# Loading an expert's second weight matrix in eight indirect pieces instead of four pairs

**Trace summary.** How to read it: one execution, slowest core, us unless ns; L and a number is a source line. 1 busy time by engine, 2 the same in 40 slices (tenths; PEclk the granted TensorE clock), 3 DMA queues, 4 the chain that set the end, 5 groups by cost and what they waited for, 6 DMA issues and landing times.

```text
span 1661.8 us, 26270 instructions; the slowest of 8 cores (1627.4 to 1661.8 us)
## 1 busy us (share of the span) xinstructions
PE 1502.0 (90%) x11663; PEld 797.9 (48%) x11678; DVE 590.9 (36%) x901; ACT 494.3 (30%) x603; POOL 285.3 (17%) x390
## 2 busy tenths in 40 slices
PE   3998999997899999699999699989999989987487
PEld 1554445543644545544445454464444464447233
DVE  3866578553420211421121321142011142125367
ACT  4876633333420111421110321142111042125233
POOL 2433211222200100300100210030010030011440
PEclk9999999999699999699999689979999969985699
DMA  9999903573469889748979819946988960003797
GB/s 236 278 270 283 209 21 71 98 144 77 102 127 163 167 152 166 153 115 153 166 148 165 178 41 157 179 133 126 158 173 140 168 150 26 1 26 78 192 314 229
DMA packets 55600, 246.42 MB, mean 148 GB/s; under 512 B 13502, under 2 KB 13758, under 8 KB 47552
## 3 DMA queue, kind: packets, MB, share of 16 engines
q0 software_dynamic: 25968, 163.65, 54.9%
q1 hardware_dynamic: 26928, 76.16, 13.5%
q10 hardware_dynamic: 2592, 4.94, 0.8%
HBM read 601.22 MB, written 32.51 MB: 381 GB/s over the span
## 4 chain that ended last, share of the span: by engine, by line
PE 79%; DMA 8%; DVE 4%; issue 3%; ACT 2%; POOL 2%; another core or an unknown queue 1%; SPq 0%; DVEq 0%; ACTq 0%; POOLq 0%
PE ps_all L832 29%; PE ps_all L809 27%; PE ps_all L561 16%; PE ps_all L554 4%; DMA hg<-h_scr,tok 3%; DVE mid L1332 2%; DMA xst<-x_pre 2%; PE ps_all L777 1%; DMA xst<-x_own 1%; DMA w1h<-w1d 1%; ACT xnp L885 1%; DVE ob L1371 1%; DVE moe L1362 1%; POOL hg L483 1%
## 5 line engine op out<-in xcount | busy, mean ns | idle before, releaser
L809 PE MATMUL ps_all<-hgT,w1h 128*128 128x0 bf16 x3840 | 515.3, 283 | 23.8 <-issue 10.2
L832 PE MATMUL ps_all<-mid,w2h 128*128 128x0 bf16 x3840 | 495.0, 280 | 17.5 <-issue 13.7
L809 PEld LDWEIGHTS ps_all<-hgT,w1h 128*128 128x128 bf16 x3840 | 260.4, 101 | 264.6 <-issue 23.5
L832 PEld LDWEIGHTS ps_all<-mid,w2h 128*128 128x128 bf16 x3840 | 253.1, 101 | 243.3 <-issue 17.6
L1332 DVE TENSOR_SCALAR mid<-ps_all,b1s 128x512 bf16<-128x512 f32 x240 | 173.6, 748 | 397.3 <-PE ps_all L809 345.6
L998 ACT ACTIVATE mid<-ps_all,b1s 128x512 bf16<-128x512 f32 x240 | 159.3, 687 | 426.7 <-PE ps_all L809 402.9
L1340 DVE TENSOR_SCALAR yT<-ps_all,b2s 128x512 bf16<-128x512 f32 x60 | 45.1, 751 | 467.1 <-PE ps_all L832 467.1
L1006 ACT ACTIVATE yT<-ps_all,b2s 128x512 bf16<-128x512 f32 x60 | 41.2, 687 | 421.2 <-PE ps_all L832 421.2
L528 POOL DMA_INDIRECT w2h<-w2d,widx x56 | 55.3, 988 | 476.0 <-PE ps_all L832 476.0
L523 POOL DMA_INDIRECT w1h<-w1d,widx x28 | 27.8, 993 | 468.5 <-PE ps_all L809 468.5
L1039 DVE BATCH_NORM_STATS2 bst<-xst 128x6 f32<-128x512 f32 x128 | 81.0, 675 | 36.9 <-DMA xst<-x_pre 19.9
(11 more groups left out here) (188 smaller groups left out, 1090.0 us busy)
## 6 DMA issues: line engine op xcount, KB each, us to landing
xst<-x_pre SPq DMA_DIRECT2D x48, 512.0 KB, 11.4
y_scr<-ytm SPq DMA_DIRECT2D x15, 1024.0 KB
xst<-x_own SPq DMA_DIRECT2D x16, 512.0 KB, 9.2
w1h<-w1d POOLq DMA_DIRECT2D x8, 1024.0 KB, 15.3
w2h<-w2d POOLq DMA_DIRECT2D x8, 1024.0 KB, 11.4
xe<-x_own SPq DMA_DIRECT2D x16, 512.0 KB
y_out<-ob SPq DMA_DIRECT2D x16, 512.0 KB
h_scr<-hb ACTq DMA_DIRECT2D x16, 256.0 KB, 8.4
```

The source lines that it names most:

```text
L809: ins = e.matmul(bank(4 + f % 4).shape_from_register(sr), w1h[:, f // 4, kc, (f % 4) * 128:(f % 4 + 1) * 128], hgT[:, kc, :].shape_from_re ...
L832: ins = e.matmul(bank(d % 2).shape_from_register(sr), w2h[:, d, fc, :], mid[:, fc, :].shape_from_register(sr), start=(fc == 0), stop=(fc = ...
```

**Starting point.**

- median of 3 runs: 1663.55 us (1657.47 to 1723.62)
- profiled execution: its time: 1663.65 us
- its span on the slowest core (core 1): 1661.8 us
- spans of all cores: 1627.4 to 1661.8 us
- busy: TensorE matmul / weight load: 1502.0 us (90%) / 797.9 us (48%)
- busy: VectorE / ScalarE / GpSimd: 590.9 / 494.3 / 285.3 us
- GpSimd's queue (q0): 163.65 MB, 54.9% of 16 engines' span

**Computes.**

```python
xn = _layernorm(x)
s = attn(xn)                       # q * running sum of v, layer norm, gate, Wo
h = xn @ W_in + b_in               # tokens t: 2048 on each core, width 1024
probs = softmax(t @ W_gate + b_gate)
topv, topi = top_k(probs, 2)       # two of 8 experts, shares normed to 1
mid  = relu(t @ W1[e] + b1[e])     # W1[e]: 1024 x 4096
eout = mid @ W2[e] + b2[e]         # W2[e]: 4096 x 1024
moe_out = sum over e of route[:, e] * eout
x + s * silu(moe_out @ W_out + b_out)
```

**Patch.** W2 lies in HBM in rows of 4096 elements, one for each expert, block of 128 columns and partition, where it lay in rows of 8192 for pairs of blocks. GpSimd issues eight indirect loads in a step, one after each block of the second product, where it issued four, one after each second block. Each block has its own semaphore, which the first loads use too, and TensorE waits for each block by itself. The table of row numbers has eight columns, and one small integer table (`hii`) moves to another place in SBUF to make room.

```diff
-    w2d = din("w2d", (NE * 4 * 128, 8192))
+    w2d = din("w2d", (NE * 8 * 128, 4096))
...
-    widx = rres("widx", (128, NS, 4), I32)
+    widx = rres("widx", (128, NS, 8), I32)
...
             def first_w2(d):
-                e.dma_start(out=w2h[:, d], in_=w2d[d // 2 * 128:d // 2 * 128 + 128, d % 2 * 4096:d % 2 * 4096 + 4096]).then_inc(s_w2[d], 16)
+                e.dma_start(out=w2h[:, d], in_=w2d[d * 128:d * 128 + 128, :]).then_inc(s_w2[d], 16)
...
-                for d in range(4):
-                    e.wait_ge(p_w2, 8 * i + 2 * d + 2)
-                    e.indirect_dma_start(w2h[:, 2 * d:2 * d + 2].rearrange("p a k f -> p (a k f)"), None, w2d,
+                for d in range(8):
+                    e.wait_ge(p_w2, 8 * i + d + 1)
+                    e.indirect_dma_start(w2h[:, d].rearrange("p k f -> p (k f)"), None, w2d,
                                          bass.IndirectOffsetOnAxis(ap=widx[:, i, d:d + 1], axis=0),
-                                         bounds_check=last_w, oob_is_err=False).then_inc(s_w2n[d], 16)
+                                         bounds_check=last_w, oob_is_err=False).then_inc(s_w2[d], 16)
...
-                    if i == 0:
-                        e.wait_ge(s_w2[d], 16)
-                    elif d % 2 == 0:
-                        e.wait_ge(s_w2n[d // 2], 16 * i)
+                    e.wait_ge(s_w2[d], 16 * (i + 1))
...
-        W2.reshape(NE, 32, 128, 4, 2, 128).transpose(0, 3, 2, 4, 1, 5)).reshape(NE * 4 * 128, 8192)
+        W2.reshape(NE, 32, 128, 8, 128).transpose(0, 3, 2, 1, 4)).reshape(NE * 8 * 128, 4096)
```

More of the change, by code:

```diff
@@ L43 @@
                ("negdup", 1), ("rev8", NE), ("iota8", NE), ("bgate", NE), ("pcol", 1),
-               ("pcol1", 1), ("tau2", 2 * NT), ("iota15", NS), ("pc128", 4), ("tri8", NE * NE),
+               ("pcol1", 1), ("tau2", 2 * NT), ("iota15", NS), ("pc128", 8), ("tri8", NE * NE),
                ("b2pm", NE * 8), ("b1pm", NE * 32)):
@@ L193, in build_nc @@
     total = rtab("total", (128, 1))
+    hii = rtab("hii", (128, 2, NT), I32)
     exi, sel_r, sel_s, nfull, chg, wrow, wrow1 = [rtab(n, (128, NS)) for n in (
@@ L206, in build_nc @@
     steps = rres("steps", (128, NS), I32)
-    widx = rres("widx", (128, NS, 4), I32)
+    widx = rres("widx", (128, NS, 8), I32)
     widx1 = rres("widx1", (128, NS, 2), I32)
     tok = rres("tok", (128, NB), I32)
-    hii = rres("hii", (128, 2, NT), I32)
     rw1, rw2 = rres("rw1", (128, NT)), rres("rw2", (128, NT))
@@ L306, in build_nc @@
         s_w1n = [sem("s_w1n%d" % i) for i in range(2)]
-        s_w2n = [sem("s_w2n%d" % i) for i in range(4)]
         s_sst = sem("s_sst")
@@ L418, in gpsimd_program @@
         def gpsimd_program(e):
-            last_w, last_w1, last_t, last_y = [e.to_reg(n - 1) for n in (NE * 512, NE * 256, T, NS * CAP)]
+            last_w, last_w1, last_t, last_y = [e.to_reg(n - 1) for n in (NE * 1024, NE * 256, T, NS * CAP)]
             for i in range(2):
@@ L1245, in step_tables @@
                 rt(e.tensor_scalar(chg[:, 0:NS - 1], chg[:, 0:NS - 1], OUT, pcol, ALU.mult, ALU.add))
-                rt(e.scalar_tensor_tensor(wrow[:, 0:NS - 1], exi[:, 1:NS], 512.0, chg[:, 0:NS - 1],
+                rt(e.scalar_tensor_tensor(wrow[:, 0:NS - 1], exi[:, 1:NS], 1024.0, chg[:, 0:NS - 1],
                                           ALU.mult, ALU.add))
@@ L1252, in step_tables @@
                                    pc128[:, 0:2].unsqueeze(1).to_broadcast([128, NS - 1, 2]), ALU.add))
-                e.tensor_tensor(widx[:, 0:NS - 1, :], wrow[:, 0:NS - 1].unsqueeze(2).to_broadcast([128, NS - 1, 4]),
-                                pc128.unsqueeze(1).to_broadcast([128, NS - 1, 4]), ALU.add).then_inc(v_tab, 1)
+                e.tensor_tensor(widx[:, 0:NS - 1, :], wrow[:, 0:NS - 1].unsqueeze(2).to_broadcast([128, NS - 1, 8]),
+                                pc128.unsqueeze(1).to_broadcast([128, NS - 1, 8]), ALU.add).then_inc(v_tab, 1)
             def tokens():
@@ L1434, in _prep_inputs @@
     put(keep, CK, "iota15", row(np.arange(NS)))
-    put(keep, CK, "pc128", row(128 * np.arange(4)))
+    put(keep, CK, "pc128", row(128 * np.arange(8)))
     put(keep, CK, "tri8", row(np.arange(NE)[None, :] < np.arange(NE)[:, None]))
```

**Effect.** Run time went up by 0.58%.

| | before | after |
|---|---|---|
| median of 11 runs | 1660.65 us | 1669.80 us |
| ratio, 95% interval | | 1.0058 (1.0037 to 1.0079) |
| profiled execution: its span, slowest core | 1661.8 us, core 1 | 1675.6 us, core 5 |

The changed kernel is slower by about 0.6%, some 9 us.

What follows compares the result with a forecast made beforehand. The prediction took the expert stage to be bound by TensorE, with the load tail on the path. It summed 1663.55 + 0 for the issues + about 1.5 for the rows to 1665 us, between 1650 and 1686.

Steps and rivals of the forecast that it cites:

- GpSimd "is far from full": Expert stage: four issues a step removed and eight added, each 988 ns on GpSimd, were to cost nothing.
- the term for the issues: GpSimd's indirect W2 loads in the expert stage: the further issues add 0 to 1663.55 us.
- The term for the rows: W2 loads: 64 x 0.96 = 61 us against 32 x 1.51 = 48 us; only about 1.5 us counted.
- asking earlier buys nothing: W2 queue does not run dry between pairs, so earlier issue only waits there; about none of 15.0 us returns.
- The wait for the gather: TensorE waits for the next step's tokens, queued behind the last W2 pair: 15.0 us; all gone would give 1649 us.

**Why the prediction was right in its direction and wrong in its cause.**

The prediction said 1665 us, 1.5 us over the 1663.55 us that it had for the kernel before, between 1650 and 1686 us. The time lies in that range: 1669.80 us beside 1660.65 us, a ratio of 1.0058 (1.0037 to 1.0079). But its sum put the whole difference on longer rows and nothing on the issues, and both terms are wrong; that the direction came out is luck.

- **The main cause.** Eight indirect issues a step in place of four cost some 7 to 9.5 us by themselves, even where they move nothing. With four empty issues a step added to the old kernel, whose rows were all out of bounds, the ratio was 1.0044 (1.0024 to 1.0064), and with 16 rows in each in place of 128 it was 1.0057 (1.0032 to 1.0082), no less than the whole change (0.0044 and 0.0057 of 1668.34 us are 7.3 and 9.5 us). While and just after GpSimd issues an indirect load, the engines of each core of one die take up each other's work late: the hand-off of a block of the second product, from its end to the start of its eviction, took 0.73 to 1.01 us on average on the four cores of that die with eight loads a step, 0.15 to 0.20 us with four, and 0.04 us on the other die. In a wide step a block takes 7 us and the hold-up is over before it ends; in the seven narrow steps of a core, whose blocks take 1 to 2 us, it is on the path. With the four empty issues the narrow steps of core 3 grew from 223.1 to 232.4 us and its span from 1656.5 to 1666.3 us.
- **The step that failed: GpSimd "is far from full", so the four further issues cost nothing.** GpSimd had time for the issues: 989 ns each, and 434.0 us of idle time before them. But an issue has a price on other engines, which the idle time of the issuing engine does not show: the term for the issues, put at 0, is the 7 to 9.5 us above. It could have been read in the old kernel: on its slowest core ScalarE and VectorE stood still until 1488.2 us, 1.4 us after four gathers had been issued, with work that had been ready since 1485.4 us or earlier, and the same step took 30 us on one die and 23 to 24 us on the other. The prediction looked at the slowest core alone and left out what stood there: TensorE waited 13.7 us for ScalarE's evictions of the results.
- **The term for the rows was wrong too.** The prediction counted 0.96 us for a row of 8 KB, where half of a 16 KB row's 1.51 us would be 0.76 us, and put 1.5 us of the difference into the sum. In the changed kernel a packet of 8 KB took 714 to 796 ns on average, against 1452 to 1563 ns for 16 KB, and the queue was busy for 55.0% of the span, after 54.9%. The 0.96 us came from 66 packets in 4 us of a stretch with other traffic. The Trainium skill (DMA: Bandwidth & Descriptors, section Measured (HBM→SBUF, 128 partitions, SWDGE, issued from GpSimd)) advises transfers of at least 1 MiB; the trace agrees as far as it goes, as pieces of 1 MiB written moved about as fast per byte as pairs of 2 MiB, and no run here has smaller pieces of a weight. The same page (section Anatomy of one DMA — SWDGE (gpsimd) path) gives each transfer about 2 us of its own and puts little of that on making the descriptors; no such 2 us is seen in the queue here, where transfers follow one another and its busy share hardly grew (54.9% to 55.0%).
- **That asking earlier buys nothing** was right: the kernel was not faster. On the die whose hand-offs are not late the change left the spans as they were: 1642.5, 1651.9, 1633.3 and 1637.7 us before, 1644.7, 1655.2, 1633.3 and 1637.8 us after (medians on one chip), so neither the loads nor the larger tables gain or cost more than 3.3 us there. With the same eight loads asked for two at a time, at the times of the old pairs, it was slower still, 1692.77 us beside 1668.34 us, so the later asking does not bring the loss back. The wait for the gather on the core that ends last did fall, from 15.0 to 3.6 us, but these are different cores, and in both kernels this wait is shorter on the die with the late hand-offs (8.0 to 15.4 us a core before and 0.7 to 12.6 us after, against 18.5 to 24.4 and 25.0 to 42.7 us on the other).
- **What stays open.** Why an issue does this on one die alone is not shown. It did not follow the kernel: on one chip all four kernels traced there, the one before among them, had the late hand-offs on cores 0 to 3, while both traces of the changed kernel, taken at other times, have them on cores 4 to 7. It may go with the chip: where the second of these was taken, the kernel before too had its three longest spans on cores 5 to 7 (medians of 1653.4 to 1660.2 us), but no trace of it was taken there. Nor is it shown which path is held up. In the blocks of the changed kernel that were over 0.3 us late GpSimd, which waits for the same block's end as the evicting engine, was as late as that engine: it started 0.24 us after it (median; 0.23 to 0.57 us), as on the cores without late blocks. So it is not the evicting engine alone that is held up, and whether the block or the word of its end comes late is open. TensorE pauses between its own matmuls as well. Why issues in a row cost more than the same number apart was not taken apart.

**What to carry to other kernels.**

Count an indirect issue of GpSimd as a cost to the engines beside it wherever their pieces of work are about as short as the issue itself: here a hand-off that took 0.04 us on one die took up to 1 us on average on the other, and loads that move nothing cost as much as full ones. Ask what waits for the first piece before cutting a load into more pieces; here nothing gained by it. Where a program runs on several cores, lay the same short step of cores of both dies side by side before predicting: a difference with no work behind it names a cost that no busy time shows.

**What the runs showed of the hardware that was not expected.**

- An indirect load whose rows are all out of bounds still makes packets in the queue: 56 of them with 128 rows added 8064 packets, 144 each, and with 16 rows 1792, 32 each. Its issue took 989 and 901 ns. The queue's busy share hardly moved: 55.7% and 55.6%, against 55.6% in the kernel before on that chip.
- The price of an issue on the other engines did not fall when it had an eighth of the rows: hand-offs of 0.71 to 0.79 us, against 0.73 to 0.81 us.
- It fell on the four cores of one die only; the others kept 0.04 to 0.09 us with the same instructions.
